# Norm order behind the linear products, rotations partly in PSUM, output projection reordered

**Trace summary.** One profiled execution on the slowest core, in us unless ns is written; L12 is line 12 of the kernel. 1 busy time (PEld: TensorE's weight loads), 2 busy tenths in 40 slices (PEclk: granted clock), 3 DMA queues, 4 the chain that ended last, 5 costly groups with the idle time before them and its releaser, 6 DMA issues. The chain is left out here.

```text
span 747.7 us, 10199 instructions; the slowest of 8 cores (732.2 to 747.7 us)
## 1 busy us (share of the span) xinstructions
PE 678.7 (91%) x3844; PEld 568.1 (76%) x3844; DVE 555.4 (74%) x735; ACT 456.1 (61%) x566; POOL 411.5 (55%) x279
## 2 busy tenths in 40 slices
PE   7987789999999999998999998999796999894895
PEld 6875767888888877787888898988586876573784
DVE  2778689999998987979789876158786466556655
ACT  1554499999998897988889943323132434533521
POOL 3685167788888778676566762288666222220110
PEclk9999999999999999999999999999898999897798
DMA  7963078777767857666868632066984950416301
GB/s 207 287 234 87 17 176 187 190 201 196 206 181 184 209 169 200 167 197 158 181 171 223 197 129 99 1 218 197 293 234 143 244 124 1 132 55 212 124 17 56
DMA packets 36835, 121.55 MB, mean 163 GB/s; under 512 B 5521, under 2 KB 7857, under 8 KB 34482
## 3 DMA queue, kind: packets, MB, share of 16 engines
q1 hardware_dynamic: 36434, 120.09, 58.3%
q10 hardware_dynamic: 352, 0.82, 0.4%
HBM read 113.51 MB, written 7.34 MB: 162 GB/s over the span
## 5 line engine op out<-in xcount | busy, mean ns | idle before, releaser
L739 PE MATMUL l_ps<-xT,nf_w 128*128 128x512 f32 (+1 forms) x1080 | 238.3, 382 | 11.7 <-DVE xT L574 4.2
L739 PEld LDWEIGHTS l_ps<-xT,nf_w 128*128 128x128 f32 x1080 | 196.9, 190 | 52.9 <-issue 8.1
L323 POOL TENSOR_TENSOR nf_w<-stage,nf_w 128x1024 fp32r<-128x1024 f32 x65 | 157.2, 2418 | 5.2
L321 POOL CAST nf_w<-stage 128x1024 fp32r<-128x1024 f32 x65 | 69.5, 1070 | 108.2 <-DVE stage L314 103.2
L815 PE MATMUL l_ps<-l_inter,nf_w 128*128 128x512 f32 x462 | 105.2, 389 | 2.1 <-POOL l_inter L678 2.1
L815 PEld LDWEIGHTS l_ps<-l_inter,nf_w 128*128 128x128 f32 x462 | 86.6, 188 | 20.5 <-POOL l_inter L678 2.5
L302 DVE SCALAR_TENSOR_TENSOR l_ps<-nf_below,l_ps 128x1024 f32<-128x1024 f32 x61 | 74.8, 1226 | 22.5 <-ACT l_ps L293 22.0
L924 POOL TENSOR_TENSOR wide<-stage,wide 128x1024 fp32r<-128x1024 f32 x24 | 59.2, 2489 | 51.1 <-ACT wide L919 43.2
L293 ACT ACTIVATE l_ps<-nf_code 128x1024 f32<-128x1024 int32 x82 | 80.2, 1009 | 0.0
L308 DVE SCALAR_TENSOR_TENSOR l_ps<-stage,l_ps 128x1024 f32<-128x1024 f32 x61 | 75.0, 1229 | 6.4
L314 DVE TENSOR_TENSOR stage<-l_ps,nf_scale 128x1024 f32<-128x1024 f32 x61 | 74.7, 1224 | 2.1
(11 more groups left out here) (160 smaller groups left out, 1049.4 us busy)
## 6 DMA issues: line engine op xcount, KB each, us to landing
nf_scale<-in_scales SPq DMA_DIRECT2D x130, 256.0 KB, 4.8
nf_code<-in_codes SPq DMA_DIRECT2D x44, 512.0 KB, 5.7
stage<-in_qkv_w SPq DMA_DIRECT2D x12, 1024.0 KB, 6.2
v<-in_codes SPq DMA_DIRECT2D x21, 512.0 KB, 5.6
l_k<-between_k SPq DMA_DIRECT2D x24, 256.0 KB, 6.3
v<-in_attn_mask SPq DMA_DIRECT2D x8, 512.0 KB, 15.1
between_k<-o_rows SPq DMA_DIRECT2D x16, 256.0 KB, 2.8
stage<-in_o_w SPq DMA_DIRECT2D x8, 512.0 KB, 5.6
```

Source lines behind the costliest of these rows:

```text
L321: self.nc.gpsimd.tensor_copy(slot[:, HI, :], self.value(u)).then_inc(self.w_hi, 1)
L323: self.nc.gpsimd.tensor_tensor(slot[:, LO, :], self.value(u), slot[:, HI, :].bitcast(F32), ALU.subtract).then_inc(self.w_lo, 1)
L739: mm = nc.tensor.matmul(ps[:, m, tokens], nf_w[:, u % weights.W_SLOTS, wa, kt * P:(kt + 1) * P], xT[:, wb, kt, tokens], start=(kt == 0 and ...
```

**Old kernel.**

- median of 3 runs (lowest to highest): 749.88 us (748.83 to 765.31)
- profiled execution, its own time / span of its slowest core: 749.41 us / 747.7 us
- spans of the eight cores: 732.2 to 747.7 us
- busy: PE / PEld / DVE / ACT / POOL: 678.7 / 568.1 / 555.4 / 456.1 / 411.5 us
- first norm, tiles 0 and 1: the step at line 119, others of the same size: 2.22 us, 0.16 us
- first up-projection matmul of the feed-forward starts: 80.09 us
- projections of q and k, line 1463: from 484.1 to about 563 us
- last output projection ends, transpose of tile 0 starts: 681.1 us, 692.1 us
- expert products at line 1550, first 48: 9.41 us, at 384 and 256 columns in turn

**Reference program.**

```python
x = _layernorm(x + _L0_attn_ref(x, W, mask))      # x @ (W masked by 32x32 blocks).T
x = _layernorm(x + _L0_ffn_ref(x, ...))           # (silu(x Wg.T) * (x Wu.T)) Wd.T, weights NF4 codes * scales, inner 2752
x = _layernorm(x + _L1_attn_ref(x, wq, wk, wv, wo))   # rotary q and k, causal softmax, 32 heads of 32, then @ wo
x = _layernorm(x + _L1_ffn_ref(x, W, b, Wq, Wk, A, Bm))   # x W.T + b + 8 weighted low-rank experts
# rotary, for each pair (x0, x1) of q and k:
#   o0 = x0 * c - x1 * s
#   o1 = x0 * s + x1 * c
```

**Patch.** In the masked layer six deferred slices instead of four are computed ahead of the transpose of tile 0 and one ahead of that of tile 1, the rest of tile 1 is taken ahead of the second norm's moments, and GpSimd's subtraction for weight unit 1 waits until the first norm's moments are done. In the rotation the two sine products are written back over their operands in PSUM, so each of the last two operations reads one operand from PSUM; TensorE may write the banks again after the sixth operation, not the fourth. GpSimd's subtraction for a half unit of projection weights is two operations of 512 columns in place of one of 1024. In the output projection fewer slices of tile 1 precede the last two of tile 0, the transpose of tile 0 precedes the last two of tile 1, and VectorE takes the residual and norm of tile 0 after four of the eight expert weight pieces.

```diff
--- before.py
+++ after.py
@@ -313,13 +313,15 @@
         dve.wait_ge(self.scale_loaded[u % 2], 32 * (u // 2 + 1))
         self.nc.vector.tensor_tensor(self.value(u), self.third(u), self.scale[:, u % 2, :], ALU.mult).then_inc(self.scaled, 1)
 
-    def split(self, pool, u):
+    def split(self, pool, u, behind=None):
         slot = self.w[:, u % self.W_SLOTS]
         pool.wait_ge(self.scaled, u + 1)
         if u >= self.W_SLOTS:
             pool.wait_ge(self.unit_done, u - self.W_SLOTS + 1)
         self.nc.gpsimd.tensor_copy(slot[:, HI, :], self.value(u)).then_inc(self.w_hi, 1)
         pool.wait_ge(self.w_hi, u + 1)
+        if behind:
+            pool.wait_ge(*behind)
         self.nc.gpsimd.tensor_tensor(slot[:, LO, :], self.value(u), slot[:, HI, :].bitcast(F32),
                                      ALU.subtract).then_inc(self.w_lo, 1)
 
@@ -346,7 +348,7 @@
     ramps_at = lambda k: [divmod(n, RAMPS) for n in range(RAMPS_UNTIL[k], RAMPS_UNTIL[k + 1])]
     unit_after = {1: 0, 4: 1}
     WARM = (10, 24)
-    DEFERRED = (0, 4, 5)
+    DEFERRED = (0, 6, 7)
     LINEAR_PASSES = ((HI, HI), (LO, HI), (HI, LO))
 
     silu_at = {(2 * c + 4 if c else 3, 2): c for c in range(CH)}
@@ -598,9 +600,8 @@
                 x1_split_lo(0)
                 dve.wait_ge(y_ready, 5)
                 ln_y.end(3, y_tile(3)).then_inc(ln_y.steps, 1)
+                x1_split_lo(1)
                 ln_y.moments(dve, 1, 2, 2)
-                for t in range(1, 2):
-                    x1_split_lo(t)
                 ln_y.on_vector(dve, 1, 3, x1[:, 3, :], y_tile(3))
                 weights.join_below(dve, IN_X)
                 weights.join(dve, IN_X)
@@ -685,7 +686,8 @@
                 for u in range(UNITS):
                     if u in product_of:
                         inter_parts(product_of[u])
-                    weights.split(pool, u)
+                    weights.split(pool, u, (ln_y.steps, ln_y.STEPS) if u == IN_X - 1 else None)
                 units.split_lo(pool, 0)
 
                 pool.wait_ge(tail_ready, 3)
@@ -921,8 +923,12 @@
     def split_lo(self, pool, u):
         for half in range(2):
             pool.wait_ge(self.hi, 2 * u + half + 1)
-            self.nc.gpsimd.tensor_tensor(self.w_half(u, LO, half), self.raw_half(u, half),
-                                         self.w_half(u, HI, half).bitcast(F32), ALU.subtract).then_inc(self.lo, 1)
+            for part in range(2):
+                cols = slice(part * BANK, (part + 1) * BANK)
+                m = self.nc.gpsimd.tensor_tensor(self.w_half(u, LO, half)[:, cols], self.raw_half(u, half)[:, cols],
+                                                 self.w_half(u, HI, half)[:, cols].bitcast(F32), ALU.subtract)
+            m.then_inc(self.lo, 1)
 
 
 def load_heads(sp, n, q_in, k_in, q_sb, k_sb, loaded):
@@ -1107,6 +1113,7 @@
         h_turned, h_hi, h_lo, y_ready, half_sum, sum_ready, out_stored = (
             sem(n) for n in ("h_turned", "h_hi", "h_lo", "y_ready", "half_sum", "sum_ready", "out_stored"))
         ln_o = LayerNorm(nc, ctx, "l1_ln", o_added, OWN_N)
+        PIECES_EARLY = 4
         ln = LayerNorm(nc, ctx, "lora_ln", sum_ready, OWN_N, ln_o)
         r = [x[:, t, :] for t in OWN_TILES]
         tokens = lambda q: SEQ if q % 2 else OWN
@@ -1283,16 +1290,22 @@
                     n, table = tokens(q), k_table if q % 2 else q_table
                     dve.wait_ge(units.used, q + 1)
                     even, odd = (ps_qk(q)[:, ab, 0:n] for ab in range(2))
-                    for ab in range(2):
-                        if q:
-                            dve.wait_ge(out_lo, 2 * q - 1 + ab)
-                        v.tensor_tensor(rot[:, 2 * ab, 0:n], even, table[:, ab, :], ALU.mult).then_inc(rotated, 1)
-                        v.tensor_tensor(rot[:, 2 * ab + 1, 0:n], odd, table[:, 1 - ab, :], ALU.mult).then_inc(rotated, 1)
-                    for ab in range(2):
-                        dve.wait_ge(rotated, 6 * q + 4 + ab)
-                        v.tensor_tensor(rot[:, 2 * ab, 0:n], rot[:, 2 * ab, 0:n], rot[:, 2 * ab + 1, 0:n],
-                                        ALU.add if ab else ALU.subtract).then_inc(rotated, 1)
+                    first, second = (rot[:, 2 * ab, 0:n] for ab in range(2))
+                    if q:
+                        dve.wait_ge(out_lo, 2 * q - 1)
+                    v.tensor_tensor(first, even, table[:, 0, :], ALU.mult).then_inc(rotated, 1)
+                    if q:
+                        dve.wait_ge(out_lo, 2 * q)
+                    v.tensor_tensor(second, odd, table[:, 0, :], ALU.mult).then_inc(rotated, 1)
+                    dve.wait_ge(rotated, 6 * q + 2)
+                    v.tensor_tensor(odd, odd, table[:, 1, :], ALU.mult).then_inc(rotated, 1)
+                    v.tensor_tensor(even, even, table[:, 1, :], ALU.mult).then_inc(rotated, 1)
+                    dve.wait_ge(rotated, 6 * q + 3)
+                    v.tensor_tensor(first, first, odd, ALU.subtract).then_inc(rotated, 1)
+                    dve.wait_ge(rotated, 6 * q + 4)
+                    v.tensor_tensor(second, second, even, ALU.add).then_inc(rotated, 1)
                     for ab in range(2):
                         dve.wait_ge(out_hi, 2 * q + ab + 1)
                         v.tensor_tensor(rows[:, q % 2, LO, ab, 0:n], rot[:, 2 * ab, 0:n],
@@ -1394,9 +1407,11 @@
                 for f in range(HEADS // FOUR - 2, HEADS // FOUR):
                     head_outputs(f)
                     head_rest(f)
-                for p in range(QHK, LIN):
+                for p in range(QHK, QHK + PIECES_EARLY):
                     piece_rest(p)
                 add_o(0)
+                for p in range(QHK + PIECES_EARLY, LIN):
+                    piece_rest(p)
                 tile_lo(0)
                 add_o(1)
                 for p in range(LIN, PIECES):
@@ -1454,7 +1469,7 @@
                             maxima.scores(pe, SCORES_IN[q, kt])
                         if kt == 0 and q >= 2:
 
-                            pe.wait_ge(rotated, 6 * (q - 2) + 4)
+                            pe.wait_ge(rotated, 6 * (q - 2) + 6)
                         if kt % (KT // 2) == 0:
                             pe.wait_ge(units.lo, 2 * u + 1 + kt // (KT // 2))
                         for ab in range(2):
@@ -1474,7 +1489,7 @@
                             pe.wait_ge(units.lo, 2 * u + 2)
                         if m == 1:
 
-                            pe.wait_ge(rotated, 6 * (QK_UNITS - 2) + 4)
+                            pe.wait_ge(rotated, 6 * (QK_UNITS - 2) + 6)
                         elif m:
 
                             pe.wait_ge(v_taken, m)
@@ -1609,15 +1624,17 @@
                 outputs(HEADS // FOUR - 2, TILES - 1)
                 for t in range(TILES):
                     outputs(HEADS // FOUR - 1, t)
-                for kt in range(6):
+                for kt in range(3):
                     project_o(1, (0,), kt)
                 project_o(0, (0, 1), 6)
                 project_o(0, (0, 1), 7).then_inc(o_ready, 1)
                 for kt in range(5, KT):
                     project_o(1, (1,), kt)
+                for kt in range(3, 6):
+                    project_o(1, (0,), kt)
+                turn(0)
                 project_o(1, (0,), 6)
                 project_o(1, (0,), 7).then_inc(o_ready, 1)
-                turn(0)
                 experts(0)
                 for kt in range(KT // 2):
                     linear(0, kt, (0, 1))
```

**Effect.** The kernel now needs 2.5% less time.

The kernel after the change took 729.5 us (median of 4 runs, 728.32 to 733.6), the kernel before 749.54 us in the same comparison. The ratio is 0.9745, with a 95% interval of 0.9697 to 0.9794: 2.6% faster, some 19 us (the two medians lie 20 us apart). The profiled execution took 729.85 us, with a span of 728.1 us on its slowest core and 714.6 us on its fastest.

The account below looks back on a forecast made before the run. TensorE was taken to set the time nearly everywhere. Waits of 5.5 + 5 + 5.5 = 16 us plus 1 us net of clock gave 749.9 - 17 = 733 us, between 726 and 742 us.

Parts of the forecast that it names:

- 16 us of waits: Whole kernel: TensorE's waits shrink by 5.5 us (masked layer), 5 us (score maxima) and 5.5 us (ahead of last layer).
- 1 us of clock net of new small waits: Whole kernel: shorter idle stretches may keep TensorE's clock up, put at 1 us net of new small waits.
- The masked layer, forecast 5.5 us: Masked layer: most of TensorE's 7.7 us of waits, for first normed tile and rest of tile 1, closes: 5.5 us.
- the shift would last: Behind the masked layer: the 5.5 us should last, as all decoding behind the waits moves up too.
- The rotations, forecast 5 us: Rotations: subtraction pairs take 1.42 us, not 5.32; about half of TensorE's 9.8 us wait for score maxima goes, 5 us.
- Ahead of the last layer, forecast 5.5 us: Ahead of the last layer: tile 0's norm starts at 685.27 us, after ScalarE's last expert pieces, not 690.80: 5.5 us earlier.
- The forecast's strongest case against the change: Rotation banks freed only after the sixth operation: six later units wait 3 us each, adding 18 us, about 754 us.

**Why the prediction was right, and which terms were off.**

**The main cause.** The change took TensorE out of waits at three places of its path. With each part alone, 5.9 us came off ahead of the feed-forward, 6.25 us in the projections of q and k and 6.25 us ahead of the last layer, 18.4 us together, of which the last part gave some 0.8 us back; the whole change brought 19 us (ratio 0.9745, 0.9697 to 0.9794), 749.5 to 729.5 us. The forecast was 16 us of waits and 1 us of clock net of new small waits, 733 us. TensorE's idle time fell from 63.3 to 48.6 us, close to the 16 us, and its busy time from 676.4 to 673.7 us (medians of the cores). So the time came out of the waits that were named, though not in the shares that were forecast. That the total came within 4 us is in part luck: two terms were 2 us too small, the feed-forward became 1.15 us shorter unforeseen, and a cost of 1.85 us in the last layer was not forecast.

**The masked layer, forecast 5.5 us.** The first feed-forward matmul started 5.55 us earlier with the whole change and 5.9 us with this part alone. TensorE's two waits, 3.5 us for the first normed tile and 4.2 us for the rest of tile 1, fell to 0.3 and 1.9 us on the slowest core. The forecast that the shift would last held: the feed-forward behind it, where ScalarE and VectorE decode the weights, took 397.5 us with the whole change and 398.65 us before, and 399.85 us with this part alone, within the spread of the cores.

**The rotations, forecast 5 us.** The forecast took half of the 9.8 us that TensorE waits for the score maxima, on the slowest core, and laid it on VectorE's rotation queue. The size was right, 4.7 us were left, but the place was not: 6.1 of the 9.8 us are one wait behind the first value product, in the stretch of the heads, and only 3.7 us lay among the projections. Slowest core, before and then after:

```profile
575.67 1.45 PE L981 MATMUL l_ps<-l_k,l_q 97*128 97x256 f32 x2 [6.10 <-DVE max_top L998]
```

```profile
558.21 1.44 PE L987 MATMUL l_ps<-l_k,l_q 97*128 97x256 f32 x2 [4.17 <-DVE max_top L1004]
```

The projections themselves became 6.95 us shorter with the whole change and 6.25 us with the two parts of the rotation alone. Of the 6.95 us, TensorE's idle time gave 3.9 us (4.9 to 1.05 us) and its busy time 3.0 us (73.2 to 70.2 us), at a granted clock of 0.97 before and 1.00 after (medians of the cores). That second part is what the forecast had put at 1 us net for the whole kernel. On the slowest core the kernel before shows, after a wait of 2.94 us, twelve matmuls of 512 columns in 5.32 us; after the change the same wait is 0.29 us and the same twelve take 2.90 us:

```profile
537.37 1.44 PE L981 MATMUL l_ps<-l_k,l_q 97*128 97x256 f32 x2 [2.94 <-DVE max_top L998]
...
538.61 5.32 PE L1463 MATMUL l_ps<-xT,wide 128*128 128x512 f32 x12
```

```profile
525.50 0.39 PE L987 MATMUL l_ps<-l_k,l_q 97*128 97x256 f32 x1 [0.29 <-DVE max_top L1004]
...
526.48 2.90 PE L1478 MATMUL l_ps<-xT,wide 128*128 128x512 f32 x12
```

The first pair is the kernel before, the second the one after. The windows view of the same two stretches, before and after, gives the granted clock as 0.50 and 1.00 (the third number from the end):

```profile
538.61:543.93 5.32, 5.32 (x14) 4.16 (x13) 0.76 (x2) 0.00 (x0) 2.65 (x2) 0.50 0.93 316
```

```profile
526.48:529.38 2.90, 2.90 (x15) 2.41 (x14) 0.76 (x2) 0.00 (x0) 2.84 (x3) 1.00 1.06 340
```

5.32 us for twelve is 0.443 us each, near twice the 0.24 us of 2.90 us: the lower level of TensorE's clock, 1.2 GHz in place of 2.4 GHz, after it had stood still. So one wait of some 3 us cost 2.4 us more behind it.

**What made the rotations shorter.** A VectorE operation with two SBUF operands waits while GpSimd is in one that reads SBUF: the sixteen additions and subtractions took 18.0 us a core with both operands in SBUF, and 8.8 us with one in PSUM and GpSimd's operations as before. One of them took 2.8 us at most before and 0.68 us after, and before the change a pair beside GpSimd took 5.32 us where a pair that began with GpSimd at rest took 1.42 us. With this part alone the projections took 74.05 us, where they had taken 78.15 us. The Trainium skill, "SBUF — State Buffer", section "Who interferes with whom", says that a VectorE instruction with two SBUF inputs contends with a GpSimd instruction that reads SBUF, that the shared ports are an exclusive lock, and that with at most one SBUF input, outside VectorE's modes that use both pairs of ports, there is no contention. This case's traces agree, by the 18.0 and 8.8 us. Halving GpSimd's operations alone left the stretch at 78.3 us: the longest single wait was shorter, but more operations waited, and the two groups of VectorE together took 37.0 us in place of 43.4 us. What the halves add to the PSUM part in the stretch, 0.8 or 2.2 us, was not settled; the 6.1 us wait behind it fell only in the runs that had them, to between 4.2 and 5.4 us.

**Ahead of the last layer, forecast 5.5 us.** The mechanism was right: VectorE has the norm ready early, and ScalarE's list is the limit. The forecast said that ScalarE would start the norm when the last expert piece was rounded, and it does. ScalarE after the change:

```profile
664.19 1.52 ACT L1234 CAST l_k<-stage 128x640 fp32r<-128x640 f32 x2 [0.45 <-DMA stage<-in_qhk_w]
665.61 1.24 ACT L140 ACTIVATE x<-x,l_ln_small 128x1024 f32<-128x1024 f32 x1
```

The last piece ends at 664.19 + 1.52 = 665.71 us, the norm starts at 665.61 us; before, 5.5 us lay between. TensorE's wait for the normed tile fell from 11.0 to 4.1 us on the slowest core, from 9.2 to 4.25 us in the median. The stretch became 7.45 us shorter, more than forecast, and 6.25 us with this part alone; the difference fits the score maxima's long wait, which lies in the same stretch and fell from 6.2 to 4.9 us (medians). VectorE's order makes nearly all of it: with that order alone and TensorE's as before, the stretch was 121.45 us against 120.85 us with both.

**What the forecast missed: a cost in the last layer.** It became 1.85 us longer (51.2 to 53.05 us). The loads of the linear weight pieces wait for VectorE's rests of the expert pieces, which free their buffers, and four of these now stand behind the norm. The DMA queue, before and after:

```profile
681.68 0.33 SPq L1139 DMA_DIRECT2D stage<-in_lin_w  x1
...
683.18 3.30 SPq L1139 DMA_DIRECT2D stage<-in_lin_w  x3
```

```profile
665.62 0.33 SPq L1146 DMA_DIRECT2D stage<-in_lin_w  x1
...
666.46 1.75 SPq L1146 DMA_DIRECT2D stage<-in_lin_w  x3
```

Before, the first of them was issued 10.4 us ahead of the transpose of tile 0 (692.09 us), after the change 1.3 us ahead of it (666.90 us). TensorE's waits for the rests of weight pieces went from 0.9 to 1.2 us before to 2.6 to 3.9 us after, over the cores, and its idle time in the last layer from 8.6 to 11.0 us, while its busy time fell from 42.4 to 41.4 us (medians). On the slowest core the last layer took 56.9 us, and there more than the waits lies in the clock. The windows view, core 5 and then core 0, the same part of the last layer:

```profile
679.00:704.00 25.00, 22.10 (x104) 18.89 (x103) 12.68 (x17) 7.57 (x9) 2.64 (x1) 0.81 0.33 106
```

```profile
671.00:696.00 25.00, 20.78 (x109) 17.19 (x108) 13.50 (x19) 7.63 (x10) 3.21 (x1) 1.00 0.30 106
```

The granted clock was 0.81 on core 5 and 1.00 on core 0; core 4 had 0.81 as well. Without these two cores the last layer's median is 52.5 us, so that some 1.3 us of the 1.85 us stand without them, and they go with the waits for late pieces. With the output projection's part alone only 0.8 us came back, with VectorE's order alone 0.5 us, and cores differ by 4 us there; the loads were not put back early in any run, so that they are the cause is read from the trace and not shown by an experiment.

**The other side.** The forecast's strongest case against the change, a wait for the banks of the rotation, now freed after the sixth operation, did not appear: no line of TensorE's waits has a projection wait for VectorE's rotation. The new wait in that stretch is up to 1.3 us, 1.1 us on the slowest core, for GpSimd's rests, whose forty-eight short operations took 65.3 us on core 0, the twenty-four long ones 60.4 us.

**What to carry to other kernels.**

Where VectorE runs beside GpSimd, look for VectorE operations whose time varies by a factor of three at one shape, and give them an operand in PSUM before making GpSimd's operations shorter; here the second, alone, did not shorten the stretch. Where an engine's fixed list sets when another may start, ask which of its entries the waiting one truly needs, then look at what the moved entries were releasing, since loads into their buffers are moved with them. A wait of TensorE can cost more than its length, as the matmuls behind it may run at half the clock; a sum of waits alone can underrate the gain. And before a wait is counted into one stage, look at when it stands: a total over the span can hold one from the next stage.

**What the runs showed that was not expected.**

In the last layer of the profiled run after the change, cores 4 and 5 spent 46 us of TensorE's busy time on what took 41 to 42 us on cores 0 and 1. The windows view gives core 5 a granted clock of 0.81 over 25 us in which it was busy for 22.10 us, more than core 0 in a stretch of the same length at 1.00. On both cores it stayed at 0.81 from 676 us to the end of their products, through 16 us and more without any idle time, while cores 6 and 7 had 1.00. So a clock below full came with TensorE fully busy, and not only behind idle time; its cause was not found.

With the masked layer's part alone, the 24 matmuls of 256 columns behind the 1.9 us wait took 4.64 us on core 2 at a granted clock of 0.63, as long as before the change behind 4.2 us (4.51 us, 0.64), while the same wait in the whole change was followed by 24 matmuls in 3.14 us at 1.00 on core 5. The same wait can be followed by either level of the clock.
